# Moving routers, turned weights and mixes among the last sixteen units of a gated cross-attention kernel

## The diff under test

The routers and the turned weights of the third and fourth tile leave units 8, 12 and 13, whose side work is a mix, for units 11, 14 and 15, whose side work is an output product. The turned weights, the scaling and the rest of the choice of the fourth tile move into the tail. There the fifth tile's mixes are added by VectorE instead of ScalarE and GpSimd, the sixth tile's mixes use banks 3 and 4, and GpSimd adds them only once VectorE has made the last choice. In the last unit VectorE takes out the weighted values before it splits the probabilities. Units count from 0.

```diff
-        ROUTE = {3: 0, 6: 1, 8: 2, 12: 3}
-        CHOOSE = {4: 0, 7: 1, 9: 2, 13: 3}
-        CHOOSE_REST = {5: 0, 8: 1, 10: 2, 14: 3}
-        TURN_W = {7: 0, 10: 1, 13: 2, 15: 3}
-        SCALE_X = {7: 0, 10: 1, 13: 2, 15: 3}
+        ROUTE = {3: 0, 6: 1, 11: 2, 14: 3}
+        CHOOSE = {4: 0, 7: 1, 12: 2, 15: 3}
+        CHOOSE_REST = {5: 0, 8: 1, 13: 2}
+        TURN_W = {7: 0, 10: 1, 15: 2}
+        SCALE_X = {7: 0, 10: 1, 15: 2}
         MIX = {8: (0, 0), 9: (0, 1), 12: (1, 0), 13: (1, 1)}
...
# SyncE, stores
-            for i in range(2, 6):
+            for i in range(2, 4):
                 sp.wait_ge(pf_ok, 2 * i - 2)
                 sp.dma_start(out_d[i * P:(i + 1) * P, :], x_tile(i)).then_inc(out_st, 16)
             sp.wait_ge(fin_ok, 6)
+            sp.dma_start(out_d[4 * P:5 * P, :], x_tile(4)).then_inc(out_st, 16)
+            sp.wait_ge(pf_ok, 6)
+            sp.dma_start(out_d[5 * P:6 * P, :], x_tile(5)).then_inc(out_st, 16)
+            sp.wait_ge(fin_ok, 8)
             sp.dma_start(out_d[6 * P:7 * P, :], x_tile(6)).then_inc(out_st, 16)
...
# TensorE, tail
             expert_mix(0, 2, 1)
+            pe.wait_ge(lg_step, 5)
+            expert_turn(5, 3)
             x_turn(3, 6, 0)
...
-            pe.wait_ge(lg_step, 5)
             router(5, 5)
...
             expert_turn(5, 5)
-            pe.wait_ge(ev_ok, 5)
-            expert_mix(7, 5, 0)
-            pe.wait_ge(ev_ok, 6)
-            expert_mix(0, 5, 1)
+            expert_mix(3, 5, 0)
+            expert_mix(4, 5, 1)
             keep_busy(6)
             pe.wait_ge(lg_step, 7)
             expert_turn(2, 6)
             pe.wait_ge(lg_step, 8)
             expert_turn(1, 7)
+            pe.wait_ge(ev_ok, 5)
             expert_mix(3, 6, 0)
+            pe.wait_ge(ev_ok, 6)
             expert_mix(4, 6, 1)
-            pe.wait_ge(ev_ok, 7)
+            pe.wait_ge(fin_ok, 5)
             expert_mix(7, 7, 0)
-            pe.wait_ge(ev_ok, 8)
+            pe.wait_ge(fin_ok, 6)
             expert_mix(0, 7, 1)
...
# ScalarE, tail
             expert_norm(5)
+            expert_scale(3)
             take_mix(7, 2, 0)
...
             take_x(4, 6, 1)
+            expert_weights(5, 3)
             take_last(3, 1, 31, slice(2, 3))
...
-            take_mix(7, 4, 0)
-            take_mix(0, 4, 1)
             expert_weights(5, 5)
             expert_scale(5)
-            take_mix(7, 5, 0)
-            take_mix(0, 5, 1)
+            take_mix(3, 5, 0)
+            take_mix(4, 5, 1)
...
# VectorE, units
+                if m >= LAG:
+                    take_out(m - LAG)
                 if m == NU - 1:
                     ...
                     minus(p_lo[:, m % 2, :], p32[:, m % 2, :], p_hi[:, m % 2, :]).then_inc(plo_ok, 1)
-                if m >= LAG:
-                    take_out(m - LAG)
...
# VectorE, tail
             choose(6, 2)
+            add_mix(7, 4, 0)
+            add_mix(0, 4, 1)
             dve.wait_ge(wt_ok, 8)
...
# GpSimd, tail
+            choose_rest(3)
             expert_low(5)
...
             choose_rest(5)
-            add_taken(4, 0)
-            add_taken(4, 1)
+            pool.wait_ge(wt_ok, 8)
+            pool.wait_ge(base_ok, 4)
             add_taken(5, 0)
             add_taken(5, 1)
```

More of the change, by code:

```diff
@@ L576, in _ @@
                 hs = slice(half * 512, (half + 1) * 512)
-                sp.wait_ge(fin_ok, 7 + half)
+                sp.wait_ge(fin_ok, 9 + half)
                 sp.dma_start(out_d[(NT - 1) * P:NT * P, hs], x_tile(NT - 1, half * 512, 512)).then_inc(out_st, 16)
@@ L1400, in take_mix @@
             def take_mix(at, i, half):
-                n = 2 * (i - 2) + half
+                n = 2 * min(i - 2, 2) + half
                 act.wait_ge(mix_ready, 2 * i + half + 1)
```

## What the kernel has to compute

```python
x = x + tanh(g_xattn[1]) * xattn(layernorm(x), ctx, Wq, Wk, Wv, Wo)   # 16 heads, 4 key heads, width 96

flat = layernorm(x)
logits = flat @ router_weight.T + router_bias        # 64 experts
scores = softmax(logits)
topk_w, topk_idx = top_k(scores, 8)
w_sum = topk_w.sum(-1)
w_dense = scatter(topk_w, topk_idx)                  # 64 wide
x = x + tanh(g_ffn[1]) * (flat * w_sum + w_dense @ expert_bias)
```

## Where the time went without the edit

| what | value |
|---|---|
| median of three runs | 1027.29 us |
| profiled execution | 1027.15 us, its span 1025.3 us |
| TensorE (PE) busy | 995.7 us, 97% of the span |
| VectorE (DVE), ScalarE (ACT), GpSimd (POOL) busy | 642.0, 654.3, 652.6 us, 63 to 64% |
| share of TensorE on the chain that ended last | 79% |
| last 25.6 us of the span (one slice), TensorE busy | 6 tenths |
| TensorE's granted clock | 9 tenths or more of full speed in every slice |

### Profiler output for the unedited kernel

One profiled execution on the slowest core, in us unless ns is written; L12 is line 12 of the kernel. 1 busy time (PEld: TensorE's weight loads), 2 busy tenths in 40 slices (PEclk: granted clock), 3 DMA queues, 4 the chain that ended last, 5 costly groups with the idle time before them and its releaser, 6 DMA issues.

```text
span 1025.3 us, 18696 instructions
## 1 busy us (share of the span) xinstructions
PE 995.7 (97%) x7256; PEld 555.7 (54%) x7256; DVE 642.0 (63%) x1089; ACT 654.3 (64%) x745; POOL 652.6 (64%) x368
## 2 busy tenths in 40 slices
PE   8999999999999999999999999999999999989896
PEld 4555444444455555555555565665655555555463
DVE  6989948754214556556565665665665665667666
ACT  5776625341213678767678776677876677787764
POOL 4468678532100479866678966678876667787855
PEclk9999999999999999999999999999999999999999
DMA  9986673753223799999999999999999999999994
GB/s 335 251 308 218 211 236 119 172 100 62 44 64 116 159 216 257 207 235 196 204 205 214 213 224 196 208 209 214 205 212 221 194 213 202 162 193 193 199 183 144
DMA packets 526156, 197.79 MB, mean 193 GB/s; under 512 B 484580, under 2 KB 511908, under 8 KB 526068
## 3 DMA queue, kind: packets, MB, share of 16 engines
q1 hardware_dynamic: 507860, 175.26, 84.4%
q10 hardware_dynamic: 18208, 21.34, 7.4%
HBM read 59.50 MB, written 13.63 MB: 71 GB/s over the span
## 4 chain that ended last, share of the span: by engine, by line
PE 79%; POOL 5%; DMA 4%; SPq 3%; DVE 3%; ACT 2%; issue 2%; ACTq 0%; DVEq 0%; POOLq 0%
PE ps L587 34%; PE ps L845 13%; PE ps L803 11%; PE ps L868 10%; PE ps L870 5%; PE ps L823 3%; DMA region_o<-region_y 2%; POOL region_y L1885 2%; SPq L559 1%; SPq L553 1%; PE ps L609 1%; ACT p L1349 1%; DVE p_max L1709 1%; POOL x_res L1885 1%; POOL region_c L1885 1%
## 5 line engine op out<-in xcount | busy, mean ns | idle before, releaser
L1885 POOL TENSOR_TENSOR region_y<-p,region_b 128x1536 f16<-128x1536 f32 x127 | 394.2, 3105 | 233.3 <-ACT region_b L1060 217.2
L1349 ACT ACTIVATE p<-ps,p_max 128x1536 f32<-128x1536 f32 x128 | 197.0, 1539 | 141.8 <-DVE p_max L1709 131.5
L1709 DVE TENSOR_REDUCE p_max<-ps 128x1 f32<-128x1536 f32 x128 | 224.7, 1755 | 71.3 <-PE ps L823 44.1
L868 PE MATMUL ps<-region_q,region_c 128*128 128x192 f16 x1536 | 208.5, 247 | 12.9 <-DMA region_o<-region_y 3.8
L1060 ACT ACTIVATE region_b<-p 128x1536 f16<-128x1536 f32 x128 | 189.7, 1482 | 24.4 <-DMA region_c<-region_b 16.1
L870 PE MATMUL ps<-region_q,region_o 128*128 128x96 f16 x1536 | 203.2, 206 | 0.0
L845 PE MATMUL ps<-region_q,region_c 128*128 128x512 f16 x768 | 187.5, 380 | 0.2 <-issue 0.2
L868 PEld LDWEIGHTS ps<-region_q,region_c 128*128 128x128 f16 x1536 | 150.5, 98 | 35.8 <-issue 10.6
L870 PEld LDWEIGHTS ps<-region_q,region_o 128*128 128x128 f16 x1536 | 150.6, 98 | 11.9
L587 PE MATMUL ps<-region_w,region_q 128*128 128x512 f16 x576 | 134.9, 379 | 0.0
L803 PE MATMUL ps<-ln_t,region_w 128*128 128x512 f16 x576 | 131.6, 379 | 0.0
(11 more groups left out here) (172 smaller groups left out, 1224.4 us busy)
## 6 DMA issues: line engine op xcount, KB each, us to landing
stage<-ctx_in SPq DMA_DIRECT2D x16, 512.0 KB, 4.6
stage<-ctx_t_in SPq DMA_DIRECT2D x15, 512.0 KB, 8.8
stage<-wo_in ACTq DMA_DIRECT2D x16, 384.0 KB, 4.6
k_scratch<-region_o SPq DMA_DIRECT2D x12, 384.0 KB, 6.5
stage<-wq_in ACTq DMA_DIRECT2D x12, 384.0 KB, 4.0
x_res<-x_in SPq DMA_DIRECT2D x8, 512.0 KB, 9.0
stage<-ft_in SPq DMA_DIRECT2D x8, 512.0 KB, 5.1
stage<-wb_in SPq DMA_DIRECT2D x8, 512.0 KB, 5.7
```

Source lines behind the costliest of these rows:

```text
L868: nc.tensor.matmul(bank(6, VW), pt_hi[:, m % PT, i, :], v_head[:, b, i, :], start=i == 0, stop=False, skip_group_check=True)
L1349: nc.scalar.activation(p32[:, m % 2, :], rows, ACT.Exp, bias=p_max[:, m % 4:m % 4 + 1], accum_out=den[:, m % 4:m % 4 + 1]).then_inc(e32_ok, 1)
L1709: nc.vector.reduce_max(p_max[:, m % 4:m % 4 + 1], rows, axis=AX, negate=True).then_inc(max_ok, 1)
L1885: return nc.gpsimd.tensor_tensor(out, a, b, op)
```

## On the chip

New time over old: 0.9979, so close to no change.

The changed kernel takes 1026.66 us (median of 12 runs), the kernel before 1028.89 us in the same runs: a ratio of 0.9979, 95% interval 0.9970 to 0.9989. That is faster by about 2.2 us, where 6.0 us were forecast, and above the upper end of the range (1025.5 us).

What follows compares the result with a forecast made beforehand. The prediction took TensorE to bound the last sixteen units and VectorE's choice for tiles six and seven to set the tail's end: 4.2 + 1.8 = 6.0 us less, giving 1021.2 us, range 1016.8 to 1025.5.

Steps and rivals of the forecast that it cites:

- three waits of TensorE at bank 6: Units 8, 12 and 13: waits of 3.3 us together and 2.3 us go; up to 5.6 us, of which 4.2 kept.
- 1.8 us net in the tail: Tail: shorter last choice on VectorE, less two added mixes, late scaling and bunched stores; net 1.8 us.
- the first, that TensorE is the limit in the last sixteen units: Last sixteen units: TensorE runs products back to back, its idle time a short list of waits; 4.2 us expected.
- the 1.4 us set aside for the queue: Last sixteen units: SyncE's nearly full transpose queue may catch some gain, so 4.2 of 5.6 us were kept.
- its way to the slower side: Waits only move to the transposes' queue, late scaling and bunched stores outweigh the choice: about 1030 us; slower given 0.06.
- VectorE's last choice sat out GpSimd's adds: Tail: four operations each sit out one GpSimd add, 0.85 us or more apiece, about 3.6 us.
- The two mixes charged to VectorE: Tail: VectorE takes two more mixes ahead of the last four, costing 1.5 us.
- ScalarE's late scaling: Tail: the fourth tile's scaling, now among the last output products, may cost 0.5 us.
- the stores, which the prediction named without a number: Tail: the fifth store now goes out close to the last two; no separate size given.

## Looking back

### Why the prediction was wrong

The prediction forecast 1021.2 us: 4.2 us from three waits of TensorE at bank 6 (for a router's logits or turned weights to be read out of it) in the last sixteen units, and 1.8 us net in the tail. The kernel became faster by 2.2 us (ratio 0.9979, interval 0.9970 to 0.9989).

**Main cause: the queue of transposes took back much of what TensorE gained.** The step that failed is the first, that TensorE is the limit in the last sixteen units, so that a wait taken from it is time taken from the kernel, and with it the 1.4 us set aside for the queue. There were two limits side by side. Every unit puts two transposes of mostly 1.4 to 1.9 us on SyncE's queue; with those of the normalised tiles and of the attention outputs it ran with hardly a pause for most of the stretch. The three waits stood where the prediction placed them, each behind a mix (which takes 0.6 us there, not 0.9), and they did go (from 5.6 to 0.5 us), and the weighting product's waits for transposes rose from 2.5 to 8.1 us. TensorE's idle time in the units fell by 1.9 us only, and of the 4.2 us 0.8 us arrived: 80.45 us for the units before, 79.62 us after; with the units' half of the change alone (routers and turned weights moved, the mixes and stores of the tail as before) the timed gain was 1.6 us (0.9984, interval 0.9970 to 0.9998). That it was the queue was shown by changing its load in both kernels. With five transposes more both took 11 to 13 us longer and the change brought nothing (1039.63 us without it, 1039.80 us with it). With five fewer they took 6 to 7 us less, with eight fewer about the same, and the change then took 3.5 and 3.3 us of TensorE's idle time in the units, where it took 1.9 us with the queue as it is. The rest of the promised 5.6 us went elsewhere: with five fewer, TensorE in the changed kernel still waits 1.1 us for turned weights and 0.8 us for a mix to be taken out.

**The clock took another part, in the profiled execution.** Of the 1.9 us of idle time that went, TensorE lost 1.1 us again by being busy longer: behind a new wait of 2.02 us for a transpose its granted clock fell to 0.50 (1.2 GHz of 2.4) for 3.4 us. The prediction counted waits only, not what a wait does to the products behind it. That this holds in most executions is not shown; each kernel was profiled once.

**The queue's fullness had been seen, and priced wrongly.** The prediction set 1.4 us aside for it, and made the case in which it takes everything its way to the slower side. What it lacked was a price from the queue's own rows: the timeline before shows it at work from 938 to 966 us with pauses of about 0.1 us. One wait of 2.5 us for a transpose was no measure of its weight: without five transposes the kernel before took 6.3 us less by the medians (3.4 us less in the units of the profiled executions), although its waits at bank 6 stayed.

**How much the queue kept is known only roughly.** With a light queue the profiles put the two kernels 5 us apart in the units, the medians only 2.6 us (five fewer) and 3.5 us (eight fewer). The 5 us come near the 5.6 us that the waits promised by luck: 1.8 and 1.9 us of them are a stretch at a granted clock of 0.50 that only the profiled kernel before has, in executions with the lowest mean clock (0.996) of their six. The 3.5 and 3.3 us of idle time that are left are in keeping with the medians. Between executions the start of these units also moves by several us (903.6 to 908.3 us in ten profiles), which blurs medians of six runs. GpSimd is busy for 65 of 72 us with the queue light, against 60 to 61 us as it is, and may be a next limit; that was not tried.

**The tail: the mechanism was right, and most of its gain was lost again.** The prediction said that VectorE's last choice sat out GpSimd's adds, at about 0.85 us for each of four operations. So it was: with those adds moved behind it, the scale of two columns fell from 1.05 to 0.22 us, and the choice from some 6.2 to 2.33 us, 3.9 us where 3.6 were forecast. The Trainium skill says, in "SBUF — State Buffer", section "Who interferes with whom", that VectorE and GpSimd share a port pair as an exclusive lock: where VectorE works in a two-port mode, the one that comes second is blocked for the other's whole instruction, and a VectorE instruction with two inputs in SBUF contends with a GpSimd instruction that reads there. This case's trace agrees: four operations of the choice took 1.05 to 1.23 us beside adds of about 1.27 us, and 0.15 to 0.23 us without them. The two mixes charged to VectorE cost 1.40 us, as forecast (1.5). A gain of 1.6 us that the prediction did not count came with it: from the end of the choice to VectorE's last mix it took 5.05 us before and, the two added mixes apart, 3.42 us after. TensorE's last eight products had run at a mean granted clock of 0.58 (1017.5 to 1021.5 us), behind 2.62 us of idleness; now they run at 1.00.

Two things took most of this back. The choice began 0.7 us later after the last exponential (26.87 against 26.13 us). The prediction gave 0.5 us to ScalarE's late scaling; TensorE waits for no such thing there, but 1.54 us for one more transpose, at 998.87. With the units' half of the change alone the stretch behind the units was 0.7 us longer than before, so the moved work costs about what the prediction set aside. And the stores, which the prediction named without a number, took most of the rest: VectorE's last mix ended 3.5 us earlier (1018.90 against 1022.42), yet the sixth tile's store waits until GpSimd is done at 1018.77, the last two tiles stand behind it in order, and the end came 5.6 us after the last mix where it had been 2.9 us. The tail's half of the change alone (the mixes of the fifth and sixth tile and the stores moved) made the kernel 1.5 us faster (0.9985, interval 0.9971 to 1.0000). The share of the stores is read from the traces; no run put them elsewhere, and whether their order or their amount holds the end back is open (three tiles go out from 1018.79 on, where two went from 1020.93 on). The forecast of 1.8 us for the tail was also summed loosely: 3.6 less 1.5 and 0.5 is 1.6, with nothing for the stores.

### What to carry to other kernels

Before a wait is counted as gain, look for the resource that would be waited for next: a queue whose pieces follow each other without a gap is a limit, even where the engine's own list of waits names it only once. Its weight is measured by taking a few pieces out of it or putting a few in, in the kernel with the change and in the one without. A wait can also cost more than its length, when the clock falls behind it; that is read from windows of a few us, not from slices of a whole profile. Where an engine's last work is made to end earlier, check that the stores behind it are not held by another engine in the same queue.

### What the runs showed of the hardware

A DMA transpose of probabilities held its queue for 1.4 us where it had pauses on both sides (at 880 us before), and for 1.4 to 1.9 us, at times 3, in the full stretch; each transpose of a normalised tile added there cost the kernel before 2.2 us (10.9 us for five).

TensorE's granted clock fell from 1.00 to 0.50 (from 2.4 to 1.2 GHz) at most 0.7 us before or after the end of idle times of 2.46 us (kernel before, 914.43), 2.65 and 2.02 us (changed kernel, 915.05 and 972.25) and 1.88 us (kernel before with five transposes fewer, 969.41), each time for about 3.4 us. It stayed at 1.00 after 2.33 us (kernel before, 974.72) and 1.85 us (changed kernel, 946.50), so the length of one idle time does not decide it. A pair of weighting products took 0.24 us at 0.50 and 0.125 us at 1.00.

In 905 to 977 us the DMA engines' busy share is 1.13, as the last figures but one of this row of the changed kernel's windows say:

```profile
905.00:977.00 72.00, 63.61 (x583) 38.49 (x580) 48.32 (x108) 55.83 (x64) 59.52 (x50) 0.95 1.13 200
```

With eight transposes fewer it is 1.00 in the same stretch, in both kernels. Whether the engines or the order of the queue limit the transposes is not shown: the same engines move 350 to 410 GB/s under the last stores, and 200 here. The Trainium skill states in "DMA: Bandwidth & Descriptors", section "Rules for kernel authors", that spreading DMAs over several issuing engines does not help bandwidth, since all run on the same DMA engines. No run here issued transposes from a second queue.
